# Cross attention on one core: the order of exponentials and evictions, of low weights and low values, and of GpSimd's rounding and sums

## The chip, the core and the metric

The kernel runs on one core of one Trainium2 chip. The metric is the device time of one execution in microseconds (us). Five engines take part: TensorE (PE, matrix products), VectorE (DVE), ScalarE (ACT), GpSimd (POOL) and SyncE (SP), which here only issues transfers. Each engine works through its own list of instructions in order, and waits on semaphores that the others raise.

## The reference, cut to what matters

The whole is a decoder layer for 16 sequences of 56 tokens: causal self attention, cross attention against 1500 context tokens with the 56 tokens themselves appended, and a mixture of low-rank experts. The change lies in the cross attention:

```python
hidden_states = jnp.concatenate([context, latents], axis=1)      # 1556 keys
q = (latents @ Wq).reshape(b, q_len, 4, 8, 128)
k = (hidden_states @ Wk).reshape(b, kv_len, 4, 128)
v = (hidden_states @ Wv).reshape(b, kv_len, 4, 128)
scores = jnp.einsum('bqhgd,bkhd->bhgqk', q, k) * 128 ** -0.5
attn = jax.nn.softmax(scores.astype(jnp.float32), axis=-1)
out = jnp.einsum('bhgqk,bkhd->bqhgd', attn, v)
```

## The kernel before, in words

**Split numbers.** Each float32 operand of a product is split into a high part, rounded by ScalarE with a Copy, and a low part, the difference, computed by VectorE or GpSimd. A product is then three matmuls (`mm3`, L84 to L88): high by high, low by high, high by low.

**Units and periods.** `cross_attention` (L810) goes over 16 sequences (units): the first, a hardware loop of 14, and the last. A unit has four periods j = 0 to 3, one for each key/value head; a head has 8 query heads of 56 tokens, so 448 query columns. The 1556 keys are cut in 13 chunks of 128 (the last has 20), and the context in 4 groups of three chunks.

**What TensorE does in a period** (L1306): it interleaves the 13 `scores` of this period with the 13 `weighted` products of the period before (weights by values, L1263). Then come 12 `values` in even periods (pairs of them share a bank, so six evictions, n = 0 to 5, L1236), or 8 `keys` in odd periods (L1225); those of period 3 belong to the next sequence. After the first of these, `turn_max` (L1281, matmuls at L1285) transposes the running maximum and so waits for the last `key_max`; after the second come `wide_max` (L1290) and `turn_sum` (L1303). At the start of an odd period the order is weighted 0, weighted 1, scores 0, and scores 0 waits for the low part of the values' eviction n = 5 (L1101), whose bank it takes over.

**ScalarE** (`period`, L1033): in the first half `scores_out` (L1008, instruction at L1013) copies each chunk of scores to SBUF, mixed with `high_weights` of the period before (L1021, L1031). `scores_out` of chunk c waits for GpSimd's sum c of the period before, since it overwrites what the sum reads. In the second half it evicts values (`high_kv`, L1006) or keys (L1003), computes the exponentials in 4 parts of up to four chunks (L1019, after VectorE's `shift`, L1121), rounds the first weights, and in periods 2 and 3 rounds the next sequence's context (`high_ctx`, L992 and L997): groups 0 and 1 in period 2, group 2 after the last `scores_out` of period 3, and group 3 after the second eviction of keys there.

**VectorE** (`period`, L1152): `key_max` over the chunks (L1110) mixed with `low_weights` (L1142), then `row_max`, the shifts, `low_kv` (L1097 keys, L1101 values), `row_sum`, `divide` and the first three `low_weights`.

**GpSimd** (`run`, L973): `sums` (L962) adds the 13 chunks of exponentials, 12 instructions (L968, then L971 eleven times), in 4 parts as the exponentials come. `low_ctx` (L955, four instructions at L959 for a group) makes the low part of the context: groups 0, 1 and 2 are placed in period 2, group 3 at the start of period 3.

**SyncE** (`run`, L921): the raw context has two slots. The transfers of group 2 and group 3 (L886 to L890) are issued in period 2 and wait for GpSimd's low part of group 0 and of group 1. Group 3 comes as two transfers, the context and then the 56 own tokens. Queued behind them are the next queries, the inverse of the sums, and the store of the output.

The order of the work is written out by hand in these four `period`/`run` functions; there is no planner.

Of the kernel before, what the change touches and what calls it, by code (L numbers as in the profile page):

```python
# [90 lines left out]
def blanks(eng, count, counted):  # L91

    for _ in range(count):
        eng.nop().then_inc(counted, 1)
# [471 lines left out]
def group_cols(g):  # L566
    return slice(g * GROUP, g * GROUP + GW[g])
# [242 lines left out]
def cross_attention(nc, split, ident, ctx_dram, xn2T, q_dram, vt_dram, oT_dram, inv_dram):  # L810
# [8 lines left out]
    with ExitStack() as stack:  # L819
# [133 lines left out]
        @block.gpsimd  # L953
        def _(pool):
            def low_ctx(unit, g):  # L955
                for c in range(DC):
                    need(pool, c_hi, unit, CX, g * DC + c + 1)
                    s = group_cols(g)
                    nc.gpsimd.tensor_tensor(clo[:, c, s], craw[:, g % 2, c, 0:GW[g]], chi[:, c, s].bitcast(F32),  # L959
                                            ALU.subtract).then_inc(c_lo, 1)  # L960

            def sums(unit, j, part):  # L962
                for c in PARTS[part]:
                    w = CW[c]
                    need(pool, exp_ok, unit, NJ * NPART, j * NPART + part + 1)
                    if c == 1:
                        need(pool, st_ps, unit, NJ, j)
                        nc.gpsimd.tensor_tensor(su[:], pr[:, 0], pr[:, 1], ALU.add).then_inc(sum_ok, 1)  # L968
                    elif c > 1:
                        need(pool, sum_ok, unit, NJ * NMAX, j * NMAX + c - 1)  # L970
                        nc.gpsimd.tensor_tensor(su[0:w], su[0:w], pr[0:w, c], ALU.add).then_inc(sum_ok, 1)  # L971

            def run(unit, first, last):  # L973
                for j in range(NJ):
                    if j == NJ - 1 and not last:
                        low_ctx(unit, 3)
                    for part in range(NPART):
                        sums(unit, j, part)
                        if j == 2 and not last and part == 1:
                            low_ctx(unit, 0)  # L980
                            low_ctx(unit, 1)
                    if j == 2 and not last:
                        low_ctx(unit, 2)

            blanks(pool, 8, m.sem("pool_blanks"))
            nc.gpsimd.memset(vtail[:].bitcast(F32), 0.0).then_inc(zero_ok, 1)
            nc.gpsimd.memset(ptail[:].bitcast(F32), 0.0).then_inc(zero_ok, 1)
            sequences(pool, run)

        @block.scalar  # L990
        def _(act):
            def high_ctx(unit, g):  # L992
                per = 32 + 16 * (g % 2)
                need(act, raw_in[g % 2], unit, per, per if g >= 2 else 16)
                need(act, kv_ps, unit, KV_BATCH, KV_FROM[3] + min(group_chunks(g)[-1] // 2 + 1, NV))
                for c in range(DC):
                    nc.scalar.activation(chi[:, c, group_cols(g)], craw[:, g % 2, c, 0:GW[g]], ACT.Copy).then_inc(c_hi, 1)  # L997

            def high_kv(unit, j, n):
                need(act, kv_ps, unit, KV_BATCH, KV_FROM[j + 1] + n + 1)  # L1000
                if j % 2:
                    g, h = n // 2, n % 2
                    nc.scalar.activation(khi[:, h, group_cols(g)], bank[:, kv_bank(j, n), 0:GW[g]], ACT.Copy).then_inc(kv_hi, 1)  # L1003
                else:
                    out = vhi[:, 2 * n:2 * n + 2].rearrange("p c d -> p (c d)")
                    nc.scalar.activation(out, bank[:, kv_bank(j, n), 0:2 * WC], ACT.Copy).then_inc(kv_hi, 1)  # L1006

            def scores_out(unit, j, c):  # L1008
                w = CW[c]
                need(act, s_ps, unit, CHUNKS, j * NCH + c + 1)  # L1010
                need(act, lo_ok, unit, NJ * NPAIRS, (j - 1) * NPAIRS + c // 2 + 1)
                need(act, sum_ok, unit, NJ * NMAX, (j - 1) * NMAX + max(c, 1))
                nc.scalar.activation(pr[0:w, c], bank[0:w, c % NBANK, 0:NQ], ACT.Copy).then_inc(s_out, 1)  # L1013

            def exponentials(unit, j, part):
                c0, c1 = PARTS[part][0], PARTS[part][-1] + 1
                w = CW[c0]
                need(act, sub_ok, unit, NJ * NPART, j * NPART + part + 1)
                nc.scalar.activation(pr[0:w, c0:c1], pr[0:w, c0:c1], ACT.Exp).then_inc(exp_ok, 1)  # L1019

            def high_weights(unit, j, p):  # L1021
                c = 2 * p
                need(act, exp_ok, unit, NJ * NPART, j * NPART + c // PART + 1)
                if p == NPAIRS - 1:
                    need(act, pv_ok, unit, CHUNKS, j * NCH)
                    for row in range(2):
                        nc.scalar.activation(ptail[row * TAIL_ROWS:row * TAIL_ROWS + TAIL], pr[0:TAIL, c], ACT.Copy).then_inc(hi_ok, 1)
                else:
                    free = j * NCH + PAIRS[p - RING][-1] if p >= RING else (j - 1) * NCH + PAIRS[latest(NPAIRS - 1, RING, p)][-1]
                    need(act, pv_ok, unit, CHUNKS, free + 1)  # L1030
                    nc.scalar.activation(pth[:, pair_slots(p)], pr[:, c:c + 2], ACT.Copy).then_inc(hi_ok, 1)  # L1031

            def period(unit, j, before, after, last):  # L1033
                ctx_next = not last
                for c in range(NCH):
                    p = c // 2 + RING
                    if before and c % 2 == 0 and p < NPAIRS:
                        high_weights(unit, j - 1, p)
                    scores_out(unit, j, c)
                    if j == NJ - 1 and ctx_next and c == NCH - 1:  # L1040
                        high_ctx(unit, 2)
                if j % 2 == 0:
                    for n in range(NV):
                        if after:
                            high_kv(unit, j, n)
                        if n == 1:
                            exponentials(unit, j, 0)
                            high_weights(unit, j, 0)
                        if n == 2:
                            exponentials(unit, j, 1)  # L1050
                            high_weights(unit, j, 1)
                        if n == 3:
                            exponentials(unit, j, 2)
                            exponentials(unit, j, 3)
                            if j == 2 and ctx_next:
                                high_ctx(unit, 0)
                        if n == 4:
                            high_weights(unit, j, 2)
                        if n == 5 and j == 2 and ctx_next:
                            high_ctx(unit, 1)  # L1060
                else:
                    for n in range(NK):
                        if after:
                            high_kv(unit, j, n)
                        if n == 1 and j == NJ - 1 and ctx_next:
                            high_ctx(unit, 3)
                        if n == 2:
                            exponentials(unit, j, 0)
                            high_weights(unit, j, 0)
                        if n == 3:  # L1070
                            exponentials(unit, j, 1)
                            high_weights(unit, j, 1)
                        if n == 4:
                            exponentials(unit, j, 2)
                            exponentials(unit, j, 3)
                        if n == 5:
                            high_weights(unit, j, 2)

            def run(unit, first, last):
                for j in range(NJ):  # L1080
                    period(unit, j, not (first and j == 0), not (last and j == NJ - 1), last)

            for n in range(NK):
                high_kv((-1, 0), NJ - 1, n)
            act.wait_ge(zero_ok, 2)
            sequences(act, run)
            for p in range(RING, NPAIRS):
                high_weights(LAST, -1, p)

        @block.vector  # L1090
        def _(dve):
# [60 lines left out]
            def period(unit, j, before, after):  # L1152
# [7 lines left out]
                if j % 2 == 0:  # L1160
# [10 lines left out]
                        divide(unit, j)  # L1171
                    low_weights(unit, j, 0)
                    low_kv(unit, j, 3)
                    low_kv(unit, j, 4)
                    low_weights(unit, j, 1)
                    low_kv(unit, j, 5)
                    low_weights(unit, j, 2)
                else:
# [608 lines left out]
```

## Time and profile before

| what | value |
|---|---|
| median of 3 runs | 2932.36 us (2923.56 to 2932.73) |
| the profiled execution's own time | 2926.87 us |
| its span, first to last instruction | 2925.1 us |
| mean granted TensorE clock | 0.987 |
| busy: PE, DVE, ACT, POOL | 95%, 72%, 58%, 54% of the span |
| cross attention | about 345 us to 2640 us of the span |

Instructions of one kind are told by line, engine, and output<-input. A time in brackets after an instruction, such as [1.38 <-DVE ca_keymax L1110], is how long its engine stood idle just ahead of it, and what ended that. Of rows in order of time the first number is the start and the second the duration in us; "x5" means five instructions merged in one row. Matmuls overlap, so a matmul's 0.37 us isn't the distance to the next one.

### The profile page before, as it was taken

What the parts mean: (1) busy time and instruction counts of PE and PEld (TensorE: products, weight loads), DVE (VectorE), ACT (ScalarE), POOL (GpSimd) and SP (SyncE); (2) the same over time, 40 slices, a digit from 0 to 9 for tenths busy, and PEclk for the clock granted to TensorE, in tenths of its full rate; (3) what the DMA queues carried; (4) which work ended last, traced back from release to release, by engine and by line L of the source; (5) the groups of instructions that cost most, each with busy time, mean ns of one, the idle gap of its engine ahead of it and who ended that gap; (6) DMA issues with size and microseconds to landing.
All of it is one profiled execution on the core that took longest, in us unless ns stands there. A gap on an engine that the chain in (4) does not pass through costs nothing. (4 is left out here: it accounts for less than half of the span.)

```text
span 2925.1 us, 51547 instructions
## 1 busy us (share of the span) xinstructions
PE 2786.4 (95%) x16380; PEld 2552.5 (87%) x16380; DVE 2107.8 (72%) x2611; ACT 1683.4 (58%) x2581; POOL 1585.9 (54%) x1161
## 2 busy tenths in 40 slices
PE   8989999999999999999999999999999999987999
PEld 6769888999898989898989899989899999975877
DVE  4622358888887888787878788878888888882344
ACT  2322446676666666666666666666666667662321
POOL 1222327575757575757575757575666657552230
PEclk9989999999999999999999999999999999998999
DMA  2146612222222222222122213131212212114521
GB/s 83 42 157 250 219 44 48 52 49 56 52 50 49 49 49 49 49 49 49 50 50 54 50 48 72 26 78 31 68 44 54 48 50 48 32 22 156 202 71 47
DMA packets 296558, 200.87 MB, mean 69 GB/s; under 512 B 226828, under 2 KB 266348, under 8 KB 295292
## 3 DMA queue, kind: packets, MB, share of 16 engines
q1 hardware_dynamic: 281328, 161.94, 21.4%
q10 hardware_dynamic: 14172, 32.51, 3.0%
q8 instruction: 152, 2.49, 0.4%
q0 software_dynamic: 816, 3.19, 0.3%
q14 instruction: 90, 0.74, 0.1%
HBM read 143.48 MB, written 50.97 MB: 66 GB/s over the span
## 5 line engine op out<-in xcount | busy, mean ns | idle before, releaser
L971 POOL TENSOR_TENSOR ca_keysum<-ca_keysum,ca_weights 128x448 f32<-128x448 f32 (+1 forms) x704 | 1055.6, 1499 | 60.0 <-POOL ca_keysum L971 0.4
L1013 ACT ACTIVATE ca_weights<-ca_bank 128x448 f32<-128x448 f32 (+1 forms) x832 | 449.9, 541 | 299.2 <-PE ca_bank L88 209.6
L1142 DVE TENSOR_TENSOR ca_weights_lo<-ca_weights,ca_weights_hi 128x896 fp32r<-128x896 f32 x384 | 564.6, 1481 | 31.5 <-ACT ca_weights_hi L1031 31.3
L1110 DVE TENSOR_TENSOR ca_keymax<-ca_bank,ca_keymax 128x448 f32<-128x448 f32 (+1 forms) x704 | 437.6, 622 | 132.5 <-ACT ca_weights L1013 112.3
L968 POOL TENSOR_TENSOR ca_keysum<-ca_weights 128x448 f32<-128x448 f32 x64 | 74.2, 1160 | 754.0 <-ACT ca_weights L1019 752.5
L1121 DVE TENSOR_TENSOR ca_weights<-ca_weights,ca_max_wide 128x1792 f32<-128x1792 f32 (+1 forms) x256 | 419.1, 1658 | 77.5 <-PE ca_max_wide L1290 77.5
L86 PE MATMUL ca_bank<-split_w_hi,split_ctx_hi 128*128 128x256 f32 x1536 | 440.9, 287 | 3.9 <-DVE ca_keymax L1110 1.5
L88 PE MATMUL ca_bank<-split_w_hi,split_ctx_lo 128*128 128x256 f32 x1536 | 431.3, 281 | 0.0
L87 PE MATMUL ca_bank<-split_w_lo,split_ctx_hi 128*128 128x256 f32 x1536 | 430.2, 280 | 0.0
L1031 ACT ACTIVATE ca_weights_hi<-ca_weights 128x896 fp32r<-128x896 f32 x384 | 364.3, 949 | 72.3 <-PE ca_out L88 54.5
L86 PE MATMUL ca_bank<-split_ctx_hi,split_w_hi 128*128 128x384 f32 (+1 forms) x1024 | 354.7, 346 | 9.7 <-DMA ca_ident<-ident 8.1
L1019 ACT ACTIVATE ca_weights<-ca_weights 128x1792 f32<-128x1792 f32 (+1 forms) x256 | 354.7, 1413 | 5.0 <-DVE ca_weights L1121 5.0
L88 PE MATMUL ca_bank<-split_ctx_hi,split_w_lo 128*128 128x384 f32 (+1 forms) x1024 | 348.6, 340 | 0.0
L87 PE MATMUL ca_bank<-split_ctx_lo,split_w_hi 128*128 128x384 f32 (+1 forms) x1024 | 347.8, 340 | 0.0
L86 PE MATMUL ca_bank<-ca_q_hi,ca_k_hi 128*128 128x448 f32 (+1 forms) x832 | 306.3, 368 | 21.4 <-DVE ca_v_lo L1101 18.8
L959 POOL TENSOR_TENSOR split_ctx_lo<-split_ctx_raw,split_ctx_hi 128x384 fp32r<-128x384 f32 (+1 forms) x240 | 309.7, 1324 | 18.7 <-ACT split_ctx_hi L997 18.7
L88 PE MATMUL ca_bank<-ca_q_hi,ca_k_lo 128*128 128x448 f32 (+1 forms) x832 | 305.6, 367 | 0.0
L86 PE MATMUL ca_out<-ca_weights_hi,ca_v_hi 128*128 128x448 f32 x768 | 283.4, 369 | 23.3 <-issue 13.0
L86 PEld LDWEIGHTS ca_bank<-split_w_hi,split_ctx_hi 128*128 128x128 f32 x1536 | 288.9, 188 | 18.8 <-DVE ca_keymax L1110 18.8
L87 PE MATMUL ca_bank<-ca_q_lo,ca_k_hi 128*128 128x448 f32 (+1 forms) x832 | 305.0, 367 | 0.0
L87 PEld LDWEIGHTS ca_bank<-split_w_lo,split_ctx_hi 128*128 128x128 f32 x1536 | 290.2, 189 | 0.0
L88 PEld LDWEIGHTS ca_bank<-split_w_hi,split_ctx_lo 128*128 128x128 f32 x1536 | 289.0, 188 | 0.0
(177 smaller groups left out, 5250.2 us busy)
## 6 DMA issues: line engine op xcount, KB each, us to landing
split_ctx_raw<-ctx SPq DMA_DIRECT2D x45, 768.0 KB, 4.9
q<-qp_q_stage_hi ACTq DMA_DIRECT2D x32, 448.0 KB, 2.5
q<-qp_q_stage_lo ACTq DMA_DIRECT2D x32, 448.0 KB, 2.7
ca_q_hi<-q SPq DMA_DIRECT2D x64, 224.0 KB, 3.4
ca_q_lo<-q SPq DMA_DIRECT2D x64, 224.0 KB, 3.8
ca_inv_wide<-inv SPq DMA_DIRECT2D x64, 224.0 KB, 3.6
oT<-ca_out_stage SPq DMA_DIRECT2D x64, 224.0 KB, 2.8
oe_o_raw<-oT SPq DMA_DIRECT2D x32, 448.0 KB, 3.4
```

Source lines behind the costliest of these rows:

```text
L86: nc.tensor.matmul(out, a[0], b[0], start=start, stop=False)
L87: nc.tensor.matmul(out, a[0], b[1], start=False, stop=False)
L88: return nc.tensor.matmul(out, a[1], b[0], start=False, stop=stop)
L959: nc.gpsimd.tensor_tensor(clo[:, c, s], craw[:, g % 2, c, 0:GW[g]], chi[:, c, s].bitcast(F32), ALU.subtract).then_inc(c_lo, 1)
L968: nc.gpsimd.tensor_tensor(su[:], pr[:, 0], pr[:, 1], ALU.add).then_inc(sum_ok, 1)
L971: nc.gpsimd.tensor_tensor(su[0:w], su[0:w], pr[0:w, c], ALU.add).then_inc(sum_ok, 1)
L1013: nc.scalar.activation(pr[0:w, c], bank[0:w, c % NBANK, 0:NQ], ACT.Copy).then_inc(s_out, 1)
L1019: nc.scalar.activation(pr[0:w, c0:c1], pr[0:w, c0:c1], ACT.Exp).then_inc(exp_ok, 1)
L1031: nc.scalar.activation(pth[:, pair_slots(p)], pr[:, c:c + 2], ACT.Copy).then_inc(hi_ok, 1)
L1110: nc.vector.tensor_tensor(mx[0:w], bank[0:w, c % NBANK, 0:NQ], pr[0:w, 0] if c == 1 else mx[0:w], ALU.max).then_inc(max_ok, 1)
L1121: nc.vector.tensor_tensor(pr[0:w, c0:c1], pr[0:w, c0:c1], wide[0:w, 0:NQ].unsqueeze(1).broadcast_to([w, c1 - c0, NQ]), ALU.subtract).then_ ...
L1142: nc.vector.tensor_tensor(ptl[:, s], pr[:, c:c + 2], pth[:, s].bitcast(F32), ALU.subtract).then_inc(lo_ok, 1)
```

## The change

Three orders change; no instruction is added, removed or resized.

1. GpSimd, period 2: `low_ctx` of group 1 moves from between sums part 1 and part 2 to behind all four parts, just ahead of group 2.
2. ScalarE, even periods: `exponentials` part 0 goes ahead of the eviction of values n = 1, part 1 ahead of n = 2, parts 2 and 3 ahead of n = 3. The condition `if after` falls away, which is true in every even period.
3. VectorE, even periods: `low_weights` of pair 1 goes ahead of the low values n = 4 in place of behind it.

```diff
@@ -978,8 +978,8 @@
                         sums(unit, j, part)
                         if j == 2 and not last and part == 1:
                             low_ctx(unit, 0)
-                            low_ctx(unit, 1)
                     if j == 2 and not last:
+                        low_ctx(unit, 1)
                         low_ctx(unit, 2)
@@ -1041,19 +1041,20 @@
                 if j % 2 == 0:
                     for n in range(NV):
-                        if after:
-                            high_kv(unit, j, n)
                         if n == 1:
                             exponentials(unit, j, 0)
-                            high_weights(unit, j, 0)
                         if n == 2:
                             exponentials(unit, j, 1)
-                            high_weights(unit, j, 1)
                         if n == 3:
                             exponentials(unit, j, 2)
                             exponentials(unit, j, 3)
-                            if j == 2 and ctx_next:
-                                high_ctx(unit, 0)
+                        high_kv(unit, j, n)
+                        if n == 1:
+                            high_weights(unit, j, 0)
+                        if n == 2:
+                            high_weights(unit, j, 1)
+                        if n == 3 and j == 2 and ctx_next:
+                            high_ctx(unit, 0)
                         if n == 4:
                             high_weights(unit, j, 2)
@@ -1171,8 +1172,8 @@
                     low_weights(unit, j, 0)
                     low_kv(unit, j, 3)
+                    low_weights(unit, j, 1)
                     low_kv(unit, j, 4)
-                    low_weights(unit, j, 1)
                     low_kv(unit, j, 5)
                     low_weights(unit, j, 2)
```

## Rows read from the trace of the kernel before

**Rows 1.** TensorE in the profile's first part: busy time and share, weight loads, other engines.
```profile
PE 2786.4 (95%) x16380; PEld 2552.5 (87%) x16380; DVE 2107.8 (72%) x2611; ACT 1683.4 (58%) x2581; POOL 1585.9 (54%) x1161
```

**Rows 2.** Who TensorE waited for, whole run: total us, times, longest.
```profile
PE ca_max_wide L1285 <- DVE ca_keymax L1110: 22.1, 16, 1.5
...
PE ca_bank L86 <- DVE ca_v_lo L1101: 18.8, 28, 1.1
PE ca_out L86 <- issue: 13.0, 13, 1.3
```

**Rows 3.** TensorE in order of time: transposes of the maximum, period 3 of one unit.
```profile
1350.54 0.64 PE L1285 MATMUL ca_max_wide<-ca_ident,ca_keymax 128*112 128x128 f32 x4 [1.38 <-DVE ca_keymax L1110]
```

**Rows 4.** Who ScalarE waited for between 1342 and 1352 us.
```profile
ACT ca_weights L1013 <- POOL ca_keysum L971: 4.7, 5, 1.9
```

**Rows 5.** ScalarE in order of time, period 3: first and last chunk of scores copied.
```profile
1333.12 0.55 ACT L1013 ACTIVATE ca_weights<-ca_bank 128x448 f32<-128x448 f32 x1
...
1349.14 0.53 ACT L1013 ACTIVATE ca_weights<-ca_bank 20x448 f32<-20x448 f32 x1 [0.68 <-POOL ca_keysum L971]
```

**Rows 6.** GpSimd in order of time, periods 2 and 3 of the same unit.
```profile
1322.26 8.26 POOL L971 TENSOR_TENSOR ca_keysum<-ca_keysum,ca_weights 128x448 f32<-128x448 f32 x6
1330.48 12.59 POOL L959 TENSOR_TENSOR split_ctx_lo<-split_ctx_raw,split_ctx_hi 128x384 fp32r<-128x384 f32 x8
1343.03 6.08 POOL L971 TENSOR_TENSOR ca_keysum<-ca_keysum,ca_weights 128x448 f32<-128x448 f32 x5
1350.16 3.95 POOL L959 TENSOR_TENSOR split_ctx_lo<-split_ctx_raw,split_ctx_hi 128x384 fp32r<-128x384 f32 x4 [1.05 <-ACT split_ctx_hi L997]
```

**Rows 7.** Period 1 of the next unit, ScalarE: its first chunk of scores.
```profile
1405.15 0.55 ACT L1013 ACTIVATE ca_weights<-ca_bank 128x448 f32<-128x448 f32 x1 [0.28 <-PE ca_bank L88]
```

**Rows 8.** The same period 1, VectorE: its last three steps of the maximum.
```profile
1418.13 2.03 DVE L1110 TENSOR_TENSOR ca_keymax<-ca_bank,ca_keymax 128x448 f32<-128x448 f32 x3 [0.68 <-ACT ca_weights L1013]
```

**Rows 9.** The same period 1, TensorE: its transposes of the maximum.
```profile
1420.65 0.60 PE L1285 MATMUL ca_max_wide<-ca_ident,ca_keymax 128*112 128x128 f32 x4
```

**Rows 10.** TensorE: first scores of period 3.
```profile
1332.12 0.47 PE L86 MATMUL ca_bank<-ca_q_hi,ca_k_hi 128*128 128x448 f32 x1 [1.06 <-DVE ca_v_lo L1101]
```

**Rows 11.** ScalarE, period 2: exponentials part 0, evictions of values n = 4 and 5.
```profile
1319.05 1.69 ACT L1019 ACTIVATE ca_weights<-ca_weights 128x1792 f32<-128x1792 f32 x1
...
1328.73 0.57 ACT L1006 ACTIVATE ca_v_hi<-ca_bank 128x512 fp32r<-128x512 f32 x1
...
1330.05 0.57 ACT L1006 ACTIVATE ca_v_hi<-ca_bank 128x512 fp32r<-128x512 f32 x1
```

**Rows 12.** VectorE, period 2: shift part 0, low values 4, low weights 1, low values 5.
```profile
1315.26 2.02 DVE L1121 TENSOR_TENSOR ca_weights<-ca_weights,ca_max_wide 128x1792 f32<-128x1792 f32 x1 [1.12 <-PE ca_max_wide L1290]
...
1329.33 0.69 DVE L1101 TENSOR_TENSOR ca_v_lo<-ca_bank,ca_v_hi 128x512 fp32r<-128x512 f32 x1 [2.92 <-ACT ca_v_hi L1006]
1329.94 1.53 DVE L1142 TENSOR_TENSOR ca_weights_lo<-ca_weights,ca_weights_hi 128x896 fp32r<-128x896 f32 x1
1331.39 0.68 DVE L1101 TENSOR_TENSOR ca_v_lo<-ca_bank,ca_v_hi 128x512 fp32r<-128x512 f32 x1
```

**Rows 13.** ScalarE, period 0 of the next unit: eviction of values n = 5.
```profile
1402.64 0.60 ACT L1006 ACTIVATE ca_v_hi<-ca_bank 128x512 fp32r<-128x512 f32 x1 [1.32 <-PE ca_bank L88]
```

**Rows 14.** TensorE: first scores of period 1, the next unit.
```profile
1404.09 0.46 PE L86 MATMUL ca_bank<-ca_q_hi,ca_k_hi 128*128 128x448 f32 x1 [0.28 <-DVE ca_v_lo L1101]
```

**Rows 15.** SyncE: transfer of the own tokens, the second part of group 3.
```profile
1344.19 0.54 SPq L890 DMA_DIRECT2D split_ctx_raw<-xn2T  x1
```

**Rows 16.** Transfers into the raw context, 1250 to 1400 us: issue to landing.
```profile
DMA to landing us min/median/max: 4.3/4.7/6.2
```

**Rows 17.** ScalarE, period 3: rounding of context group 3.
```profile
1353.71 1.82 ACT L997 ACTIVATE split_ctx_hi<-split_ctx_raw 128x404 fp32r<-128x404 f32 x4
```

**Rows 18.** VectorE, period 3: low part of the keys' eviction n = 6.
```profile
1366.43 0.57 DVE L1097 TENSOR_TENSOR ca_k_lo<-ca_bank,ca_k_hi 128x404 fp32r<-128x404 f32 x1
```

**Rows 19.** TensorE: first scores of the next unit's period 0.
```profile
1369.48 0.36 PE L86 MATMUL ca_bank<-ca_q_hi,ca_k_hi 128*128 128x448 f32 x1
```

## The prediction

> **What bounds the kernel now.** I read the busy shares first: TensorE is busy for 95% of the span, and the next engine, VectorE, for 72% [rows 1]. Only what makes TensorE idle, or adds work to it, can move the end. So the second view is the table of who TensorE waited for [rows 2]. Two waits there belong to the lines that the change reorders: 22.1 us in 16 waits of the maximum's transposes for the last step of the running maximum, and 18.8 us in 28 waits of the first scores of an odd period for the last low values. The third, 13.0 us of "issue" at the loop's jump, is untouched. The ceiling of a change that only reorders is therefore 22.1 + 18.8 = 40.9 us, 1.4%. The last view is each engine in order of time over one unit (1311 to 1441 us), to see what is late and why. The unit is repeated 14 times in the loop, with the same pattern.
>
> **The wait for the maximum.** The transposes of period 3 start at 1350.54 after 1.38 us idle [rows 3]. What is late is not VectorE but ScalarE ahead of it: between 1342 and 1352 us its copies of scores wait five times for GpSimd's sums, 4.7 us in all [rows 4], and the last copy starts at 1349.14 [rows 5]. GpSimd is late because eight low context instructions (12.59 us, 1.57 each) stand ahead of the last five sums, which run from 1343.03 to 1349.11 [rows 6]. In period 1, where nothing stands between the sums, the first copy is at 1405.15 [rows 7] and the last step of the maximum ends at 1418.13 + 2.03 = 1420.16, 15.0 us later [rows 8]; the transposes start at 1420.65 with no idle [rows 9]. In period 3 the first copy is at 1333.12 [rows 5], so at period 1's pace the maximum would be ready at 1348.1, where the transposes, without their idle time, would come at 1350.54 - 1.38 = 1349.16. The wait falls away with 1 us to spare, if the sums are in time.
>
> **Part 1, GpSimd.** Group 1 moves behind the five sums, so each sum ends by four low context instructions earlier: 4 x 1.57 = 6.3 us. ScalarE waited for up to 1.9 us at once [rows 4], so this covers it. The work moved isn't free: group 1's low part gates the transfer of group 3 on SyncE, and TensorE's keys of that group. GpSimd's block of eight and five ends at 1349.11 in whatever order; group 1 now ends it, in place of at 1343.03. That is the risk, priced below.
>
> **Part 2, ScalarE.** Exponentials part 0 starts at 1319.05 [rows 11], though its shift ended at 1315.26 + 2.02 = 1317.28 [rows 12]: the engine was waiting for the values' eviction n = 1. It can start some 1.7 us earlier, and so can the sums. The block's end becomes 1349.11 - 1.7 = 1347.4. The evictions n = 1 to 3 come later by 0.5 to 1.2 us (an estimate: up to 1.69 us of exponentials [rows 11] now ahead of them, less the earlier start). TensorE needs none of them soon: value 5 takes value 0's bank, which isn't moved, and the banks of 1 to 3 are needed only by scores 1 to 3 of the next period. I cost them at nothing; if a low value 3 were late by over 3 us this would change. The eviction n = 4 starts at 1328.73, behind a rounding of context, and may come up to 0.9 us earlier.
>
> **Part 3, VectorE.** In period 2 the first scores wait 1.06 us [rows 10]. The chain is: VectorE idles 2.92 us for value 4, then does low weights 1 for 1.53 us, and only then value 5 at 1331.39, though its eviction was done at 1330.05 + 0.57 = 1330.62 [rows 11, 12]. With low weights 1 moved into the idle stretch, value 5 starts when its eviction ends. In period 0 the eviction n = 5 itself waits for TensorE [rows 13], and the wait left is 0.28 us [rows 14]. This is the floor, since the same eviction and subtraction lie behind TensorE's last value matmul. So the gain is 1.06 - 0.28 = 0.78 us for a unit in period 2, and nothing in period 0. Part 2 alone would also bring most of it, so the two don't add up.
>
> GpSimd and VectorE slow each other. Low context takes 1.57 us in the stretch with low weights, and 3.95 / 4 = 0.99 us later, beside the shifts [rows 6]. The low weights moved may meet a sum. Bounds for them are 1.53 us as now [rows 12], and, held up for one whole low context of 1.57 us more, 3.1 us; from about 1327 (behind value 3) even 3.1 us end at 1330.1, and value 4 (0.69) ends at 1330.8, 0.2 us after value 5's eviction [rows 11, 12], so the gain lies between 0.6 and 0.78 us. I take the lower, since the neighbour stays the same engine doing the same kind of work.
>
> The Trainium skill ("SBUF — State Buffer", section "Who interferes with whom") says that a VectorE instruction with two SBUF inputs and a GpSimd instruction that reads SBUF exclude each other for a whole instruction, while one with at most one SBUF input does not contend. By that rule group 1, behind the last low weights, would cost 4 x 0.99 = 4.0 us in place of 6.3, but the collisions would go to the sums instead and the block's end stays; the trace agrees in that both kinds of GpSimd work are slow beside low weights.
>
> **The new risk, priced.** Group 3's second transfer is issued 1344.19 - 1343.03 = 1.16 us after group 1's low part [rows 6, 15] and lands 4.3 to 6.2 us later, median 4.7 [rows 16]. I take the median: 1347.4 + 1.16 + 4.7 = 1353.3. ScalarE rounds group 3 at 1353.71 now [rows 17], and would want it at 1353.71 - 1.38 - 0.78 = 1351.55. It is held for 1.7 us. What comes last behind it is the low part of keys 6, done at 1367.00 [rows 18], needed by the next unit's scores at 1369.48 [rows 19]: slack 2.48 us. So I cost it at nothing. Queued behind the transfer on SyncE, the next queries (also needed at 1369.48) go out some 4 us later and still land over 10 us ahead. Low part 3 on GpSimd then delays period 3's sums by at most as much, which nothing on TensorE waits for until the next period's end.
>
> **The sum.** The wait for the maximum: 22.1 us in 16, of which one is in the last unit, which has no context to round and keeps it; 15 x 1.38 = 20.7 us. The wait for values: 18.8 us in 28 is 14 x (1.06 + 0.28); 14 x 0.78 = 10.9 us. Together 31.6 us off the profiled execution's 2926.9: **2895.3 us**, 1.1% less. The median of the runs shown is 5.5 us above that execution, and the lowest 3.3 us below.
>
> **Rivals.**
> - *Only the GpSimd part pays.* Low weights 1 collide with sums and value 5 stays where it is. Against: the idle 2.92 us ahead of value 4. Gives 2926.9 - 20.7 = 2906.2. Chance 0.14.
> - *Only the values' wait goes.* ScalarE or VectorE turn out late by themselves in period 3. Against: period 1 has the same work and no wait. Gives 2926.9 - 10.9 = 2916.0. Chance 0.06.
> - *No gain* (the reorder does not do what it says, since other waits close the gaps at once): 2927. For: TensorE has so little idle time that any lag shows. Chance 0.05.
> - *More than forecast.* The 0.28 us go too, 28 x 0.28 = 7.8, and a little of the rest: 2887. Chance 0.05.
> - *Slower: group 3 arrives too late.* ScalarE stops in period 3 for the transfer, and with it evictions of keys, exponentials and weights. It decides once ScalarE is held longer than 2.48 us, that is when group 1's low part ends after 1348.2. To lose all the gain it must be held 2.48 + 2.16 = 4.6 us. Without part 2's head start, with one more collision (0.9) and the slowest landing, 1350.0 + 1.16 + 6.2 = 1357.4, a hold of 5.8: 3.3 us x 15 = 50 us lost, 2945 in all. Chance 0.04.
>
> The main case keeps 0.66.
>
> **How the numbers follow.** The range runs from 2887 (the ceiling nearly reached) to 2912, which holds the rival with the GpSimd part alone and the 5.5 us by which runs differ; left out are the values alone, no gain and slower, together 0.15. About 0.3% (8.8 us) is what a measurement can tell from no change. Faster: 0.66 + 0.14 + 0.05, and 0.04 of the values alone, whose 10.9 us is near the bound: 0.89. Same: 0.07. Slower: 0.04.
>
> **What would show it.** In the changed kernel the transposes' wait in period 3 should be gone, leaving one wait of 1.4 us of 16; the waits for low values should be near 28 x 0.28 = 8 us; ScalarE's copies in period 3 should wait for TensorE, not for the sums; exponentials part 0 should start within 0.1 us of the shift's end. The last low context of group 1 should end 1.7 us before the place where the block ends now (1347.4 for 1349.11), with ScalarE held 1 to 2 us ahead of group 3's rounding. I am wrong if TensorE shows a new wait at the next unit's start or keys of period 3, or if the maximum's wait stays at over 10 us.

## The result, and the profile after

The changed kernel takes 2904.64 us (median of 4 runs, 2900.14 to 2906.49) beside 2931.43 us for the kernel before: ratio 0.9912, 95% interval 0.9891 to 0.9933. Timed a second time (`after_again`) the ratio was 0.9940 (0.9927 to 0.9952); the two intervals just meet. It is faster by some 18 to 27 us, where 31.6 was forecast. The profiled execution took 2906.49 us, 20.4 less than the profiled one of before.

The table of who TensorE waited for shows the forecast gains and one wait that wasn't forecast (engine, output and line, what was waited for; total us, times, longest). VectorE's and TensorE's own lines are one higher than before, so L1097, L1101 and L1285 are L1098, L1102 and L1286 here.

```profile
PE ca_bank L86 <- DVE ca_k_lo L1098: 14.6, 12, 1.8
...
PE ca_bank L86 <- DVE ca_v_lo L1102: 6.7, 28, 0.3
...
PE ca_max_wide L1286 <- DVE ca_keymax L1111: 1.4, 1, 1.4
```

Against [rows 2]: the wait for the maximum fell from 22.1 us in 16 to the single 1.4 of the last unit, and the wait for low values from 18.8 to 6.7, which is 28 x 0.24. Against them stands 14.6 us of waiting for low keys, where the same table of the kernel before has:

```profile
PE ca_bank L86 <- DVE ca_k_lo L1097: 0.6, 1, 0.6
```

The rows in order of time below show where this wait stands: ahead of the first scores of the next unit's period 0. The keys that come late are those made in period 3.

ScalarE's table says why, over the whole run:

```profile
ACT split_ctx_hi L997 <- DMA split_ctx_raw<-xn2T: 45.6, 14, 4.0
```

It is held 3.3 us a unit by the transfer of group 3. GpSimd in order of time in one unit, from the last five sums on:

```profile
1330.94 8.16 POOL L971 TENSOR_TENSOR ca_keysum<-ca_keysum,ca_weights 128x448 f32<-128x448 f32 x5
1339.07 7.88 POOL L959 TENSOR_TENSOR split_ctx_lo<-split_ctx_raw,split_ctx_hi 128x384 fp32r<-128x384 f32 x8
1349.19 4.13 POOL L959 TENSOR_TENSOR split_ctx_lo<-split_ctx_raw,split_ctx_hi 128x404 fp32r<-128x404 f32 x4 [2.25 <-ACT split_ctx_hi L997]
```

Group 1 is now the first half of the row at 1339.07 (7.88 us for eight), 0.99 us for each instruction where it was 1.57 in the stretch of [rows 6]; the five sums ahead of it cost 8.16 us where they cost 6.08. VectorE's low weights now run beside the sums (two of them start at 1330.55 and 1333.04). By the Trainium skill ("SBUF — State Buffer", section "Who interferes with whom") a VectorE instruction with two SBUF inputs and a GpSimd instruction that reads SBUF exclude each other, whichever kind of GpSimd work it is; these rows agree.

**A unit whose hold costs TensorE time.** SyncE: the second transfer of group 3 goes out at 1620.93.

```profile
1620.93 0.54 SPq L890 DMA_DIRECT2D split_ctx_raw<-xn2T  x1
```

ScalarE starts the rounding 5.8 us later, and its last evictions of keys come together at the end:

```profile
1626.75 1.83 ACT L997 ACTIVATE split_ctx_hi<-split_ctx_raw 128x404 fp32r<-128x404 f32 x4 [4.01 <-DMA split_ctx_raw<-xn2T]
...
1637.89 0.87 ACT L1003 ACTIVATE ca_k_hi<-ca_bank 128x404 fp32r<-128x404 f32 x2
```

VectorE, the low keys 6 and 7 behind low weights 1:

```profile
1639.15 1.05 DVE L1098 TENSOR_TENSOR ca_k_lo<-ca_bank,ca_k_hi 128x404 fp32r<-128x404 f32 x2
```

TensorE, the next unit's first weighted product and first scores:

```profile
1637.20 0.46 PE L86 MATMUL ca_out<-ca_weights_hi,ca_v_hi 128*128 128x448 f32 x1 [0.96 <-issue]
...
1639.85 0.47 PE L86 MATMUL ca_bank<-ca_q_hi,ca_k_hi 128*128 128x448 f32 x1 [1.17 <-DVE ca_k_lo L1098]
```

The step from the first weighted product to the first scores is 2.65 us here; it was 1369.48 - 1368.16 = 1.32 in the unit of [rows 19] (its first weighted product started at 1368.16).

**The transfer itself is later.** These lines give the two transfers of group 3 between 540 and 2600 us, the context and the own tokens: size, and median from issue to landing in us. Before:

```profile
split_ctx_raw<-ctx SPq DMA_DIRECT2D x14, 696.0 KB, 4.6
split_ctx_raw<-xn2T SPq DMA_DIRECT2D x14, 112.0 KB, 4.3
```

In the changed kernel the context has the same 4.6, and the own tokens, the transfer that ScalarE waits for, have:

```profile
split_ctx_raw<-xn2T SPq DMA_DIRECT2D x14, 112.0 KB, 5.6
```

Taken one by one, the own tokens landed in 4.2 to 4.5 us in all 14 units before. In the changed kernel they took 4.2 to 4.4 us in five units and 5.2 to 5.8 in nine, and these nine are the units in which ScalarE was held for over 3.2 us. Beside each of the 14 transfers of the changed kernel, and beside none of the kernel before, a 16 KB packet of the queue for instructions begins 2.9 to 3.6 us after the issue and takes about 1 us. Whether it is what delays the landing is not shown, since it is there in the five quick units too.

**Where all the time went.** Idle time in this profile misses small gaps, as a matmul of 0.37 us is followed by the next after 0.20 us. So I took the starts of TensorE's matmuls from the timeline, cut each period at first weighted product, first scores, first values or keys, and transposes of the maximum, and averaged over 13 units between 540 and 2480 us (us; W is the first weighted product, S the first scores, K/V the first keys or values, max the transposes; "no transfer" and "halves" are two of the experiments below):

```
                      W to S   S to K/V  K/V to max  max to next W    sum
before       period 3   2.44     14.64      3.74        17.37       38.19
             period 0   1.32     14.54      1.52        16.87       34.25
changed      period 3   1.58     14.33      2.10        17.22       35.23
             period 0   2.43     14.86      1.52        16.88       35.69
no transfer  period 3   1.58     14.34      2.10        17.10       35.11
             period 0   1.32     14.58      1.51        16.88       34.28
halves       period 3   1.58     14.34      2.10        17.21       35.23
             period 0   1.32     14.55      1.51        16.89       34.26
```

Periods 1 and 2 are the same in all four within 0.05 us. Period 3 gained 2.96 us a unit: 0.86 at its first scores, 1.64 ahead of the maximum, 0.31 among its scores, where the table of waits shows nothing, and 0.15 in the stretch with the loop's jump, which by itself varies from 16.7 to 17.7 us from unit to unit. Period 0 lost 1.44: 1.11 ahead of its first scores and 0.32 among its scores.

The 0.32 is not spread evenly. In eleven of the 13 units the stretch is some 0.1 us longer than before. In the other two it takes 16.1 and 16.2 us, and there TensorE's granted clock was at 0.50, the lower of its two levels (1.2 and 2.4 GHz), for some 3.4 us behind the wait for low keys. The profile's shares, for such a stretch and for the same place in the unit shown above:

```profile
802.90:806.00 3.10, 3.10 (x8) 2.83 (x9) 3.10 (x3) 0.91 (x2) 2.94 (x3) 0.50 0.01 3
1639.90:1643.00 3.10, 3.10 (x15) 2.87 (x16) 3.10 (x3) 2.38 (x4) 2.94 (x3) 1.00 0.01 3
```

Behind the length of the stretch (3.10 us) stand TensorE's busy time and its matmuls, 8 where there are 15 at the full clock; the granted clock is the last but two. Just ahead of the two stretches TensorE had waited 1.76 and 1.23 us for low keys. Units with waits of 1.31 to 1.57 us kept the full clock, so the length of this wait alone does not decide it. In the loop of the kernel before, and of the kernel with halves, the granted clock never fell. So about 3 us of the loss in period 0 go to matmuls at the lower clock, right behind the wait.

The net gain is 1.52 us a unit, 21.3 us in 14 units, against the 20.4 between the profiled executions.

### The profile page after: what moved, and what is told of

It is laid out like the page before. It is cut to its first block and busy times, and to the rows that moved or that the text cites. A ratio compares the mean times of both kernels' runs of the same rounds, so it can differ in the third digit from the quotient of the medians.

```text
span 2904.7 us, 51547 instructions
## 1 busy us (share of the span) xinstructions
PE 2787.4 (96%) x16380; PEld 2555.9 (88%) x16380; DVE 2119.8 (73%) x2611; ACT 1685.0 (58%) x2581; POOL 1579.9 (54%) x1161
## 3 DMA queue, kind: packets, MB, share of 16 engines
q1 hardware_dynamic: 281328, 161.94, 21.3%
## 5 line engine op out<-in xcount | busy, mean ns | idle before, releaser
L971 POOL TENSOR_TENSOR ca_keysum<-ca_keysum,ca_weights 128x448 f32<-128x448 f32 (+1 forms) x704 | 1093.9, 1554 | 60.0 <-POOL ca_keysum L971 0.4
L86 PE MATMUL ca_bank<-ca_q_hi,ca_k_hi 128*128 128x448 f32 (+1 forms) x832 | 308.9, 371 | 23.5 <-DVE ca_k_lo L1098 14.6
L959 POOL TENSOR_TENSOR split_ctx_lo<-split_ctx_raw,split_ctx_hi 128x384 fp32r<-128x384 f32 (+1 forms) x240 | 266.3, 1141 | 44.1 <-ACT split_ctx_hi L997 44.1
```

The lines of the kernel that those rows point to most:

```text
L86: nc.tensor.matmul(out, a[0], b[0], start=start, stop=False)
```

## The experiments

Theory, formed on the profile after: the three parts don't add up, as they act through the same wait; ScalarE's part sets the gain, and GpSimd's part gives back what it gains, because group 3's transfer leaves too late. Rival: the parts are worth what the prediction gave each, and the loss has another cause. Every ratio below is to the kernel before, timed on the same chip.

**One part at a time.** Each kernel is the one before with one hunk of the diff: `low_ctx(unit, 1)` moved (GpSimd), exponentials ahead of evictions (ScalarE), low weights 1 ahead of low values 4 (VectorE); the fourth has the last two.

> GpSimd's part alone (group 1's low context behind all sums), ScalarE and VectorE as before. Theory (late transfer): the 15 waits for the maximum go (20.7 us), but without ScalarE's head start group 1's low part ends some 0.9 us later against period 3 than in the changed kernel, so ScalarE is held about 4.2 us for group 3's transfer, and TensorE waits about 2 us for low keys at each of 14 unit starts (28 us). Net: no faster than before, 2930 to 2940. Rival (the parts add up as the prediction summed them): 20.7 us faster, about 2910, and no wait for low keys over 5 us in all.

> ScalarE's part alone (exponentials ahead of evictions in even periods). Theory: sums start 1.7 us earlier, so the wait for the maximum falls from 1.38 to about 0.4 us, and the wait for low values in period 3 from 1.06 to about 0.4, with no wait for low keys, since group 1's low context keeps its place: about 24 us faster, 2907. Rival (sum of the prediction's parts): only the values' wait goes, some 10 us, 2921.

> VectorE's part alone (low weights 1 ahead of low values 4). Theory: period 3 starts 0.7 us earlier, but the sums on GpSimd do not, so the wait for low values falls to 0.3 us and the wait for the maximum grows from 1.38 to about 2.1 us: nothing gained, 2928 to 2932. Rival (additive): 10.9 us faster, 2920, the maximum's wait unchanged at 1.4.

> The changed kernel without GpSimd's part. Theory: the whole 1.7 us of head start on the sums is saved in each of 15 units, 25 us, about 2906: as fast as the changed kernel, with a wait for the maximum of about 0.5 us left and none for low keys. Rival (additive): 10.9 us, 2920.

```
GpSimd alone       2916.95 us   ratio 0.9963 (0.9949 to 0.9978)
ScalarE alone      2910.21 us   ratio 0.9936 (0.9922 to 0.9951)
VectorE alone      2925.01 us   ratio 0.9992 (0.9979 to 1.0005)
ScalarE + VectorE  2910.19 us   ratio 0.9939 (0.9926 to 0.9953)
```

*ScalarE alone* can't be told from all three parts (0.9912 and 0.9940). Both expectations were off: it gained 18 us, and not by shortening the maximum's wait, which is whole:

```profile
PE ca_max_wide L1286 <- DVE ca_keymax L1111: 22.1, 16, 1.5
...
PE ca_bank L86 <- DVE ca_v_lo L1102: 6.7, 28, 0.3
```

Keys 0 waits for the maximum of chunk 9, and the transposes for that of chunk 12; the copies between them come at the pace of the sums, so this 1.38 us stays as long as GpSimd is the slower. This is read from the order of the work; the runs bear it out in that the wait is still 21.3 to 22.1 us in all three kernels that leave GpSimd's part out. The head start was spent ahead of it: in period 3 first scores to keys 0 takes 14.33 us for 14.64, and the first scores start 0.86 earlier.

*ScalarE + VectorE* is no faster than ScalarE alone. The expectation of 25 us, with the maximum's wait down to about 0.5 us each, was a miss: it gained 18 us, and that wait stayed.

*VectorE alone* gains nothing that can be told, as my theory had it, though the wait appears in a place that I hadn't named. The low values' wait went, and the same time came back ahead of keys 0, since the sums were no earlier:

```profile
PE ca_max_wide L1285 <- DVE ca_keymax L1110: 21.9, 16, 1.5
...
PE ca_bank L86 <- DVE ca_keymax L1110: 13.1, 16, 1.4
...
PE ca_bank L86 <- DVE ca_v_lo L1101: 8.5, 28, 0.3
```

*GpSimd alone* gains 11 us (6 to 15), between both expectations. The execution that was profiled is the longest of its five, 2932.28 us beside 2915 to 2923, so this trace does not show the 11 us: in it period 3 gains 1.96 us a unit and period 0 loses 1.91, with the granted clock at the lower level in four units. How much of the gain the late transfer takes back would then differ from one execution to the next. The new wait is there without the other parts:

```profile
PE ca_bank L86 <- DVE ca_v_lo L1101: 18.9, 28, 1.1
PE ca_bank L86 <- DVE ca_k_lo L1097: 17.7, 15, 1.7
```

**Is it the transfer?** Four kernels on the changed one. The first leaves out the load of group 3, so that its results are wrong: `for g in (2, 3)` becomes `for g in (2,)` on SyncE, `high_ctx(3)` no longer waits for a transfer, and the end of the slot is zeroed once at the start. The second splits the load (new lines only; the one load of group 3 goes, that of group 2 stays):

```diff
+            def load_half(seq, k):
+                g, c = NG - 1, slice(2 * k, 2 * k + 2)
+                w = S_CTX - g * GROUP
+                sp.dma_start(craw[:, 1, c, 0:w], ctx_dram[seq, :, c, g * GROUP:g * GROUP + w]).then_inc(raw_in[2 + k], 16)
+                sp.dma_start(craw[:, 1, c, w:w + T], xn2T[:, c, bass.ds(seq * T, T)]).then_inc(raw_in[2 + k], 16)
...
+                        for k in range(2):
+                            need(sp, c_lo, unit, CX, DC + 2 * (k + 1))
+                            sp.nop().then_inc(issue, 1)
+                            load_half(seq + 1, k)
...
                 for c in range(DC):
+                    if g == 3 and c % 2 == 0:
+                        need(act, raw_in[2 + c // 2], unit, 32, 32)
```

The third does it in quarters, one row block each. The fourth leaves the load and moves `high_ctx(unit, 3)` from behind keys 1 (`n == 1`) to behind keys 2 (`n == 2`).

> The changed kernel with the two transfers of context group 3 left out (its rounding reads what lies in the slot: group 1's columns, and zeros behind them), so nothing waits for them. Theory (late transfer): ScalarE's 45.6 us of waiting for it go, TensorE's 14.6 us of waiting for low keys go to under 2 us, some 3 us of loop issue come back: 10 to 12 us faster than the changed kernel, about 2894. Rival (ScalarE and VectorE are late in period 3 by their own work, now that TensorE is faster): the wait for low keys stays above 8 us, 2901 or more.

> The changed kernel, group 3 loaded in two halves (two of the four row blocks each, context and own tokens), each issued as soon as GpSimd has done the same half of group 1, and rounded as it lands. Theory: the last half is smaller, and lands sooner: ScalarE's hold falls from 3.3 us a unit to about 2.2, below the slack of 2.2 to 2.5 measured, so TensorE's wait for low keys falls from 14.6 to under 4 us: about 2896. Rival (landing is all fixed latency, and two more issues of 0.55 us come on top): hold 3.5 us or more, 2905 or more.

> As the halves, in four parts (eight transfers of group 3). Theory: the part that counts is 174 KB and 28 KB issued behind the last low context instruction: hold about 1.7 us, wait for low keys under 2 us, about 2894. Rival: SyncE's eight issues of 0.55 us queue up, or small transfers are slow, and the hold is no shorter than with halves.

> The changed kernel, ScalarE rounding group 3 behind its eviction of keys 2 in place of behind keys 1. Theory: only the eviction (0.47 us) fits into the hold, so ScalarE is done about 0.4 us earlier, and TensorE's wait for low keys falls by 0.4 x 12 = 5 us to about 10: 2900 to 2902. Rival (what is late is the low part of keys 2 and not the whole chain of ScalarE behind the hold): the wait for low keys goes, 2893.

```
no transfer of group 3   2880.79 us   ratio 0.9845 (0.9828 to 0.9863)
halves                   2884.08 us   ratio 0.9849 (0.9833 to 0.9866)
quarters                 2883.26 us   ratio 0.9846 (0.9830 to 0.9862)
rounding behind keys 2   2910.06 us   ratio 0.9941 (0.9926 to 0.9956)
```

The load was the cause: with group 3's transfers left out the wait for low keys is 0.6 us, and the gain is larger than forecast, since the theory counted only the 14.6 us that the waits show and not the slower scores behind them. The halves reach the same time with all work done, and beat the 2896 us expected of them. Each half is also issued as its part of the slot comes free, and rounded as it lands. The transfers of group 3 between 540 and 2600 us are these, where the changed kernel has 4.6 and 5.6 us:

```profile
split_ctx_raw<-ctx SPq DMA_DIRECT2D x28, 348.0 KB, 3.0
...
split_ctx_raw<-xn2T SPq DMA_DIRECT2D x28, 56.0 KB, 2.8
```

The second half, the one that counts, has its own tokens landed 2.9 to 3.6 us after the issue. ScalarE's wait for the transfer falls from 45.6 us to 3.0 over the whole run, and ScalarE isn't held at all in this unit; it waits only for TensorE's keys, by the same 0.73 us as before the change:

```profile
1335.06 1.82 ACT L1006 ACTIVATE split_ctx_hi<-split_ctx_raw 128x404 fp32r<-128x404 f32 x4
1337.60 0.49 ACT L1012 ACTIVATE ca_k_hi<-ca_bank 128x384 fp32r<-128x384 f32 x1 [0.73 <-PE ca_bank L88]
```

The Trainium skill says ("Perfetto Trace Analysis", section "DMA Optimizations") that splitting a transfer may let some parts start sooner, and may end the whole sooner where the DMA engines are generally idle. Here they are busy for 21% of the time on the mean, and the runs agree; but in the changed kernel's 6.1 us from 1620.9 on, while the own tokens and the next queries land, they are busy for 89%. Quarters bring nothing more: no hold was left to shorten. The rounding behind keys 2 was a miss: the wait for low keys was 18.5 us in 15 and not 10. ScalarE's wait for the transfer shrank to 9.7 us, but the exponentials then started behind the same two instructions as before, so the chain to keys 7 was no shorter. The rival there falls too: it isn't keys 2 that is late, but all that is behind the hold.

**Do the parts add up once the transfer is in time?**

> The changed kernel itself, timed again beside the others. Theory: as before, ratio 0.991, about 2903; every other run of this set is read against it.

> GpSimd's part alone with group 3 loaded in two halves; ScalarE and VectorE as before. Theory (the late transfer ate this part's gain): ScalarE's wait for the transfer falls from 51.7 us to under 15, TensorE's wait for low keys from 17.7 to under 3, and the part brings the 1.9 us a unit that it gains in period 3, some 27 us: about 2900. Rival (the part is worth 11 us by itself, whatever the transfer does): 2915.

> GpSimd's and ScalarE's parts with the halves, low weights 1 left behind low values 4. Theory (ScalarE's part alone clears the values' wait, as it did in the run of ScalarE's part alone): as the changed kernel with halves, 2884, wait for low values 6.7 us. Rival (VectorE's part is needed): wait for low values over 12 us, 2890 or more.

> The changed kernel with group 3 in halves, again, on the same chip as the changed kernel. Theory: 20 us below the changed kernel (1.44 us a unit in period 0, 14 units), about 2884.

```
changed kernel, again          2909.91 us   ratio 0.9940 (0.9927 to 0.9952)
GpSimd alone, halves           2898.59 us   ratio 0.9899 (0.9885 to 0.9913)
GpSimd + ScalarE, halves       2884.06 us   ratio 0.9853 (0.9839 to 0.9867)
all three, halves, again       2886.13 us   ratio 0.9856 (0.9841 to 0.9870)
```

GpSimd's part alone goes from 11 us (6 to 15) to 30 (25 to 34) with the transfer in time, with its low values' wait (18.8 us) still whole and the wait for low keys at 0.6. ScalarE's part brings another 14 on top. VectorE's brings nothing: without it the wait for low values is 6.7 us as with it. The changed kernel with halves is 1.5% faster than the kernel before and faster than the changed one: 23.8 us in this set, where 20 were expected. Its two ratios agree.

## Why the prediction was right or wrong

- **The wait for the maximum: right.** It went in 15 of 16 places. The stretch from keys 0 to the transposes fell by 1.64 us, more than the 1.38 idle. Some 0.17 of the rest is the overlap of two matmuls, which the idle time leaves out.
- **The wait for low values: right in place and size**, 0.86 us a unit for 0.78, and 0.24 us left each time for the 0.28 named as the floor. (The prediction bounds the gain by 0.6 and 0.78 us and writes that it takes the lower, but its sum takes 0.78; with 0.6 it would be 8.4 us in place of 10.9.) But which part does it was told too generously for VectorE's: it pays nothing alone, for the sums on GpSimd then hold keys 0 instead, and nothing on top of ScalarE's.
- **"The new risk, priced": the step that failed.** The prediction calls itself wrong if TensorE shows a new wait at the next unit's start, and this wait came. The mechanism was named, with its route over keys 6 and its slack of 2.48 us, and costed at nothing because ScalarE would be held 1.7 us. It was held 3.3 on average and 4.0 in the unit above. Set against period 3's first scores (1332.12 - 0.78 before, 1603.08 after), the three terms of the 4.0 were: group 1's low part ended 0.7 us later than reckoned (1618.81 + 1.00), the second transfer took 5.8 us where the median of 4.7 was taken, from a range given up to 6.2, and ScalarE wanted group 3 0.6 us sooner, because period 3 had sped up by more than the waits removed. The median of 4.7 is of all transfers into the raw context; this one had 4.3 before and has 5.6 now, and it is the landing that parts the units that lose from those that don't. The slack itself was about right: of the five units held 2.2 to 2.5 us four lost 0 to 0.5 us at the first scores, and the nine held 3.3 to 4.0 lost 0.9 to 1.9. The fifth, which lost 1.2, is the last of the loop, where the stretch that holds the jump in the others is 16.2 us for their 16.7 to 17.7. The cost is 1.44 us a unit, 20 us, of which some 3 us are the lower clock behind the wait, which the prediction does not consider.
- **The sum.** 31.6 forecast; in its own terms 2.96 us a unit gained where 2.16 was counted, less 1.44 where nothing was. Two errors of opposite sign left the total inside the range, which is in part luck. The rivals: "slower" has the right mechanism, and its point (hold over 2.48 us) was passed in nine units of 14, but at 1.44 us a unit and not 3.3. "Only the GpSimd part pays", at 2906.2, came nearest the measured time and is wrong: ScalarE's part alone does as well.
- **Head start:** exponentials part 0 did start with the shift's end, ScalarE's wait for the shift being 74 us in 64 where it had been 5.0 in one; this is the part that alone brought as much as all three. GpSimd's brings more by itself, 30 us, once the transfer is in time.

## What to carry to other kernels

When work is moved back in a queue to free the critical path, follow what its completion gates: here a slot, a transfer and a rounding, on three other engines; price that chain with the slow landing, since the wanted time also moves forward by all that the change gains. Parts that act on one wait don't add up: ask of each what is next late behind it (with VectorE's part, the sums). And where a transfer into a freed slot is on the path, split it along the order in which the slot comes free.

## What the runs showed that I had not expected

Half the size landed sooner: 348 KB in 3.0 us for 4.6 of the 696 KB, 56 KB in 2.8 for 4.3 or 5.6 of the 112 KB; landing isn't all fixed time. The same transfer at another moment of the unit landed 1.3 us later in nine units of 14, and why is open. TensorE lost 20 us to a cause for which the table of waits shows 14.6. The distances between starts show the rest: the wait itself costs 1.11 us a unit, 15.5 in 14 units, as idle time leaves out the overlap of two matmuls; about 3 us are the two stretches at the lower clock; the others are some 0.1 us a unit among the scores. The pace of period 3's scores went from 13.87 to 13.72 us from first to last in one unit with no wait in sight in either; why is open.
